# The second layer's key projection made in the last steps of the first attention, and expert results in six lanes

**Profile.** How to read it: one execution, slowest core, us unless ns; L and a number is a source line. 1 busy time by engine, 2 the same in 40 slices (tenths; PEclk the granted TensorE clock), 3 DMA queues, 4 the chain that set the end, 5 groups by cost and what they waited for, 6 DMA issues and landing times. The chain is left out here.

```text
span 896.4 us, 13107 instructions
## 1 busy us (share of the span) xinstructions
PE 830.5 (93%) x4337; PEld 698.0 (78%) x4337; DVE 654.3 (73%) x1285; ACT 396.9 (44%) x1010; POOL 431.7 (48%) x386
## 2 busy tenths in 40 slices
PE   5889999999999999999999999987989999899980
PEld 4778888888888888888888888766878687678860
DVE  4888788867778867778876788774372667799975
ACT  4744244334335324424434424344124536788970
POOL 5488558336347535436633633402020148777730
PEclk9999999999999999999999999999999969899995
DMA  8401102001101101101300120007100678899607
GB/s 330 167 1 64 55 1 107 12 1 48 72 1 58 59 0 47 71 1 42 122 0 0 51 90 1 1 1 289 58 12 1 264 263 285 285 307 353 230 35 283
DMA packets 25946, 91.13 MB, mean 102 GB/s; under 512 B 6577, under 2 KB 7089, under 8 KB 18849
## 3 DMA queue, kind: packets, MB, share of 16 engines
q1 hardware_dynamic: 19744, 81.00, 24.3%
q0 software_dynamic: 6144, 9.46, 3.0%
HBM read 86.23 MB, written 14.68 MB: 113 GB/s over the span
## 5 line engine op out<-in xcount | busy, mean ns | idle before, releaser
L370 POOL TENSOR_TENSOR qT<-straight,turned 128x512 f32<-128x512 f32 x64 | 83.1, 1300 | 141.5 <-DVE turned L594 141.3
L478 ACT ACTIVATE probs<-bank,negmax 128x128 f32<-128x128 f32 x256 | 90.7, 366 | 136.1 <-DVE negmax L605 136.1
L594 DVE TENSOR_TENSOR turned<-bank,sinT 64x512 f32<-64x512 f32 x160 | 110.2, 689 | 2.2
L129 PE MATMUL bank<-wo_hi,oT_hi 128*128 128x512 f32 x256 | 100.5, 393 | 6.2 <-DVE oT_lo L618 6.2
L129 PE MATMUL bank<-xT_hi,wq_hi 128*128 128x512 f32 x256 | 104.4, 408 | 2.0 <-DVE xT_lo L105 2.0
L131 PE MATMUL bank<-xT_hi,wq_lo 128*128 128x512 f32 x256 | 100.2, 391 | 0.0
L131 PE MATMUL bank<-wo_hi,oT_lo 128*128 128x512 f32 x256 | 99.8, 390 | 0.0
L130 PE MATMUL bank<-wo_lo,oT_hi 128*128 128x512 f32 x256 | 99.8, 390 | 0.0
L130 PE MATMUL bank<-xT_lo,wq_hi 128*128 128x512 f32 x256 | 99.6, 389 | 0.0
L485 ACT ACTIVATE pT_hi<-bank 128x512 fp32r<-128x512 f32 x64 | 38.3, 599 | 128.0 <-PE bank L763 128.0
L592 DVE TENSOR_TENSOR straight<-bank,cosT 128x512 f32<-128x512 f32 x80 | 55.3, 691 | 40.5 <-PE bank L131 36.6
(11 more groups left out here) (229 smaller groups left out, 2079.8 us busy)
## 6 DMA issues: line engine op xcount, KB each, us to landing
ring<-in_ew SPq DMA_DIRECT2D x28, 1024.0 KB, 8.5
raw_big<-in_wq SPq DMA_DIRECT2D x8, 1024.0 KB, 4.7
raw_big<-in_wo SPq DMA_DIRECT2D x8, 1024.0 KB, 4.8
early_w<-in_ew SPq DMA_DIRECT2D x8, 1024.0 KB, 9.1
ring<-picked SPq DMA_DIRECT2D x8, 512.0 KB, 7.3
raw_k<-in_wk SPq DMA_DIRECT2D x8, 256.0 KB, 5.0
ctx_raw<-in_ctxT SPq DMA_DIRECT2D x4, 512.0 KB, 5.9
raw_v<-in_wv SPq DMA_DIRECT2D x8, 256.0 KB, 5.0
```

Of the source, the lines that this page charges most:

```text
L129: nc.tensor.matmul(out_, hi, r_hi, start=start, stop=False)
L370: nc.gpsimd.tensor_tensor(dst, straight[:, k, :], turned[:, k, :], ALU.add).then_inc(rope_sum, 1)
L478: ex = nc.scalar.activation(probs[:, u % 2, h, :], bank_scores[u % 2][:, h * S:(h + 1) * S], ACT.Exp, bias=negmax[:, u % UNITS, h:h + 1], ...
L594: last = nc.vector.tensor_tensor(turned[dst, k, :], bank[src, :], sinT[src, tok], ALU.mult)
```

**Old kernel.**

| | before |
|---|---|
| time, median of 3 runs | 898.7 us (898.57 to 900.42) |
| the profiled execution's own time, and its span | 898.27 us, 896.4 us |
| PE busy over the span | 830.5 us (93%) |
| DVE, POOL, ACT busy | 654.3, 431.7, 396.9 us |
| PE, DVE, ACT, POOL busy in 580 to 610 us (last steps of the first attention) | 21.9, 22.1, 10.8, 2.8 us |
| the same in 620 to 650 us (linear layer and keys) | 30.0, 12.7, 7.1, 0.0 us |
| mean granted TensorE clock, 610 to 620 us | 0.83 |

**Task.**

```python
x = x + jnp.tanh(g_xattn[0]) * _L0_xattn_ref(_layernorm(x), ctx_4096, ctx_4096, ...)   # 32 heads, 8 key heads, rotary, Wo
x = x + jnp.tanh(g_ffn[0])   * _L0_ffn_ref(_layernorm(x), L0_ffn_W_q, ...)             # one dequantized 512x512 linear
x = x + jnp.tanh(g_xattn[1]) * _L1_xattn_ref(_layernorm(x), ctx_4096, ...)             # one head of 512
x = x + jnp.tanh(g_ffn[1])   * _L1_ffn_ref(_layernorm(x), ...)                         # 32 experts, top 2
# x and ctx_4096: (8, 128, 512) float32

# in _L1_xattn_ref
Q = jnp.einsum('btx,dx->btd', text, Wq) + bq
K = jnp.einsum('bpx,dx->bpd', features, Wk) + bk     # depends on ctx_4096 and weights only
scores = jnp.einsum('btd,bpd->btp', Q, K) * scale
```

**Change tried.** The keys' projections 0 to 6 leave the second block. They are put, one a step, into steps 4 to 7 of head 7 and the three draining steps; projection 7 stays, at the head of the second block. Their weights (already loaded in the first block before) are split there, in step 3 to 6 of head 7. The parked weight of the linear layer is read back in the first block instead of the second, which needs other places for many tiles. The output projection of a step with such a projection now comes after `attend`, as in the steps that have a projection of their own. The second block's forward products follow each other without keys between them. The expert results have six lanes in place of four.

```diff
+            EARLY_STEPS = {(KVH - 1, step): step - 4 for step in (4, 5, 6, 7)} | {(KVH, step): step + 4 for step in range(3)}
+            CHUNK_OF_STEP = {3: 0, 4: 1, 5: 2, 6: 3}
...
+                    sp.wait_ge(rope_mul, KVH * ITEMS)
+                    sp.dma_start(weight[:, :, :], w_parked).then_inc(f_words, 16)
...
+                    def key_weights_rest(c):
+                        pool.wait_ge(wo_lo_s, KVH * GR)
+                        pool.wait_ge(g_whi, c + 1)
+                        nc.gpsimd.tensor_tensor(w_lo[:, :, columns(c)], loaded[:, :, columns(c)],
+                                                w_hi[:, :, columns(c)].bitcast(F32), ALU.subtract).then_inc(g_wlo, 1)
...
+                            if isinstance(g, int) and g == KVH - 1 and step in CHUNK_OF_STEP:
+                                key_weights_rest(CHUNK_OF_STEP[step])
...
+                    def key_weights_upper():
+                        act.wait_ge(g_in[0], 16)
+                        act.wait_ge(v_mm, 2 * KVH)
+                        for c in range(KC):
+                            nc.scalar.activation(w_hi[:, :, columns(c)], loaded[:, :, columns(c)], ACT.Copy).then_inc(g_whi, 1)
...
+                            if isinstance(g, int) and g == KVH - 1 and step == 3:
+                                key_weights_upper()
+                            if early_item(g, step) is not None:
+                                keep_key(early_item(g, step))
...
+                    def project_key(i):
+                        _, c, half = item(i)
+                        pe.wait_ge(g_wlo, c + 1)
+                        if i < 2:
+                            pe.wait_ge(rope_mul, KVH * ITEMS)
+                        elif i in (4, 5):
+                            pe.wait_ge(exp_done, KVH * UNITS - 5 + i)
+                        else:
+                            pe.wait_ge(g_kept, i - 1)
+                        for k in range(KC):
+                            mm = product(item_bank(i), w_hi[:, k, columns(c)], w_lo[:, k, columns(c)],
+                                         cT_hi[:, k, half_of(half)], cT_lo[:, k, half_of(half)], k == 0, k == KC - 1)
+                        mm.then_inc(g_mm, 1)
...
                             if u is not None:
                                 score(g, u)
+                            early = early_item(g, step)
+                            if early is not None:
+                                project_key(early)
...
-                            if att is not None and items:
+                            if att is not None and (items or early is not None):
                                 attend(g, odd, att)
                             if out_unit is not None:
                                 project_out(g, out_unit)
...
-        result = loaded
+        RESULTS = 6
...
-                project(0)
-                norm_turn(pe, 1, 4, xn)
-                norm_turn(pe, 1, 5, xn)
-                project(1)
                 pe.wait_ge(f_words, 48)
                 for c in range(KC):
                     for r in range(KC):
                         mm = nc.tensor.transpose(psum[4 + c][:, r * P:(r + 1) * P], weight[:, r, c * P:(c + 1) * P], ident[:, :])
                     mm.then_inc(f_turned, 1)
+                project(2 * KC - 1)
+                norm_turn(pe, 1, 4, xn)
+                norm_turn(pe, 1, 5, xn)
+                forward(0)
                 norm_turn(pe, 1, 6, xn)
                 norm_turn(pe, 1, 7, xn)
-                project(2)
-                project(3)
-                forward(0)
-                project(4)
                 forward(1)
-                project(5)
                 forward(2)
-                project(6)
                 forward(3)
-                project(7)
```

More of the change, by code:

```diff
@@ L138, in program @@
         shift = sb("shift", [P, NB])
+        b1 = sb("l1_bias", [P, 2, KC])
         offset_of = {}
@@ L154, in over, with columns, half_of, item @@
         def over(under, name, shape, dt=F32, skip=0):
+            offset_of.setdefault(name, offset_of[under] + skip)
             return nc.alloc_sbuf_tensor_at(name, shape, dt, offset=offset_of[under] + skip)
+        g_bias = sem("g_in_bias")
+        g_whi, g_wlo, g_mm, g_kept = (sem(f"g_{n}") for n in ("whi", "wlo", "mm", "kept"))
+        def columns(c):
+            return slice(c * P, (c + 1) * P)
+        def half_of(n):
+            return slice(n * (T // 2), (n + 1) * (T // 2))
+        def item(i):
+            return (0, i // 2, i % 2) if i < 2 * KC else (1, i % KC, i // KC - 2)
+        def item_bank(i):
+            return psum[i % 2 if i < 4 else 2 + i % 2][:, :]
         with ExitStack() as phaseA:
@@ L161, in program @@
             SECOND_KEYS = 5
-            cosT = sb("cosT", [P, T], ctx=phaseA)
+            cosT = kept("cosT", [P, T], ctx=phaseA)
             sinT = sb("sinT", [P, T], ctx=phaseA)
-            raw_big = sb("raw_big", [P, 4 * 512], ctx=phaseA)
+            raw_big = kept("raw_big", [P, 4 * 512], ctx=phaseA)
             raw_k = sb("raw_k", [P, KC, D], ctx=phaseA)
@@ L168, in program @@
             wk_hi, wk_lo = (sb(f"wk_{n}", [P, KC, D], F32R, phaseA) for n in ("hi", "lo"))
-            wv_hi, wv_lo = (sb(f"wv_{n}", [P, KC, 2 * D], F32R, phaseA) for n in ("hi", "lo"))
+            wv_hi, wv_lo = (kept(f"wv_{n}", [P, KC, 2 * D], F32R, phaseA) for n in ("hi", "lo"))
             wo_hi, wo_lo = (kept(f"wo_{n}", [P, GR, E], F32R, phaseA) for n in ("hi", "lo"))
@@ L173, in program @@
             qT = kept("qT", [P, 2, GR, HALF], ctx=phaseA)
-            straight = sb("straight", [P, 2, 512], ctx=phaseA)
+            straight = kept("straight", [P, 2, 512], ctx=phaseA)
             turned = sb("turned", [P, 2, 512], ctx=phaseA)
@@ L195, in program @@
             wmask_raw, wmask_float = (over("wo_lo", f"wmask_{n}", [P, KC, E], dt) for n, dt in (("raw", I32), ("float", F32)))
-            xn_ffn = over("wq_hi", "xn_ffn", [P, NB // 2, E])
+            xn_ffn = over("straight", "xn_ffn", [P, NB // 2, E])
+            weight = over("cosT", "weight", [P, KC, E])
+            w_lo = over("raw_big", "l1_w_lo", [P, KC, E], F32R)
+            w_hi = over("wv_hi", "l1_w_hi", [P, KC, E], F32R)
+            k1 = over("wq_hi", "l1_k", [P, KC, T])
             raw_v1 = over("oT_lo", "raw_v1", [P, KC, D])
@@ L252, in opened, with early_item @@
                 return isinstance(g, int) and g == 0 and item == SECOND_KEYS
+            def early_item(g, step):
+                return EARLY_STEPS.get((g, step)) if isinstance(g, int) else None
             def late_values(g, step):
@@ L312, in _ @@
                         sp.dma_start(dst[:], a[src]).then_inc(f_small, 16)
+                    sp.dma_start(b1[:, :, :], a["b1"]).then_inc(g_bias, 16)
                     sp.dma_start(loaded[:, :, :].bitcast(I32), a["wint"]).then_inc(f_words, 16)
@@ L330, in _ @@
                     load_queries(KVH - 1)
-                    load_out(KVH - 1)
                     sp.wait_ge(f_small, 16 * 4)
                     sp.dma_start(loaded[:, :, :], a["wk1"]).then_inc(g_in[0], 16)
+                    load_out(KVH - 1)
+                    sp.wait_ge(rope_mul, KVH * ITEMS)
+                    sp.dma_start(weight[:, :, :], w_parked).then_inc(f_words, 16)
                 @block.gpsimd
@@ L496, in values_upper, with keep_key @@
                                              ACT.Copy).then_inc(v_hi_s, 1)
+                    def key_weights_upper():
[3 more added lines that the diff above has]
+                            nc.scalar.activation(w_hi[:, :, columns(c)], loaded[:, :, columns(c)], ACT.Copy).then_inc(g_whi, 1)
+                    def keep_key(i):
+                        _, c, half = item(i)
+                        if i == 0:
+                            act.wait_ge(g_bias, 16)
+                            act.wait_ge(proj_mm, KVH * ITEMS)
+                        act.wait_ge(g_mm, i + 1)
+                        nc.scalar.activation(k1[:, c, half_of(half)], item_bank(i), ACT.Identity, bias=b1[:, 0, c:c + 1]).then_inc(g_kept, 1)
                     def group(g, odd):
@@ L641, in group @@
                                 item_products(g, item)
-                            if attend is not None and items:
+                            full = items or early_item(g, step) is not None
+                            if attend is not None and full:
                                 out_rest(g, attend)
@@ L649, in group @@
                                 add_out(g, out_unit)
-                            if attend is not None and not items:
+                            if attend is not None and not full:
                                 out_rest(g, attend)
@@ L659, in group @@
                                     norm_rstd(dve, 2, HALVES[0])
+                                    dve.wait_ge(rope_sum, KVH * ITEMS)
                                     for t in HALVES[0]:
@@ L798, in group @@
                                 project_out(g, out_unit)
```

(70 more changed lines are left out.)

**Outcome.** New time over old: 0.9826, so faster.

The changed kernel takes 883.44 us (median of 6 runs, 882.28 to 886.54), the kernel before 899.31 us (6 runs, 898.56 to 900.42): ratio 0.9826, 95% interval 0.9811 to 0.9842.

The account below looks back on a forecast made before the run. TensorE was taken to set the pace nearly everywhere, so the gain is its idle time filled: 5.5 - 1 + 2 + 1.2 + 1.5 - 0.5 = 8.7 us, giving 890.0 us, range 885.5 to 895.5.

Parts of the forecast that it names:

- Filling the waits: Last steps of the first attention: a 2.7 us projection ahead of each of six TensorE waits, 6.2 us, saves 5.5 us.
- the first projection's weights: Last steps of the first attention: the first moved projection may wait for weights split only one step before, minus 1 us.
- the change is worth the TensorE idle time that it fills: Whole kernel: gain is TensorE idle time filled, not matmuls moved, as each projection costs 2.7 us in either place.
- The head of the second block: Second block's start: no weight split first, so about 2 us of the 4.96 us gap goes, plus 1.2 us of clock.
- 1.2 us of clock: First projection after the gap, 4.41 us at low clock: fuller pipeline before and shorter gap save 1.2 of 1.7 us.
- Six lanes: Expert results: one 4.0 us ScalarE wait for a result's DMA goes, 1.7 us felt directly by TensorE; saves 1.5 us.
- What was to be lost: Second block's closely packed forwards: VectorE's normalisation and additions lengthen the 2.5 us wait for turned tiles' rest, minus 0.5 us.
- The strongest way to a slower kernel: Packed forwards: VectorE lags, low clock returns, eight forwards cost 1.7 us more each, 13.6 us, about 904 us; slower 0.05.

**Why the prediction was right in its direction and too small in its size.**

**The main cause.** The gain comes from stops of TensorE that are gone, in the stretch up to the first query projection and in the expert stage. With the parts put on one after another the medians fall from 899.3 us (before) to 895.96 us (six lanes alone), 890.39 us (also the key weights split and the linear layer's weight read back in the first block), and 883.44 us (also the projections moved into the last steps of the attention): 3.4, 5.6 and 7.0 us. The sum of the prediction had 1.5 us, 3.2 us and 4.0 us for them (the last with its 0.5 us of loss): all three parts were right in direction and too small. The move of the projections is the largest part. With them back in the second block and all else kept, six waits for VectorE's rest of the attention output, 6.2 us, were there again and the kernel took 7.0 us more.

**Filling the waits: right in mechanism, too small.** The prediction counted 5.5 us for the six waits less 1 us for the first projection's weights. The waits all went, 6.2 us, and the wait for the weights was 1.7 us: 4.5 us, as the sum had it, but by luck, as two misses of 0.7 us cancel. The step that failed is "the change is worth the TensorE idle time that it fills". It took the idle time that the profile lists before an instruction (its wait row) as the whole cost of a stop. With the projections back in the second block, two steps with a wait row of 1.08 and 0.91 us took 6.12 and 5.94 us, and a step of the same matmuls without a wait 4.78 us: the stops cost 1.34 and 1.16 us, some 0.25 us above their rows. A 128x512 matmul takes 0.39 us in the rows and the next starts 0.23 us after it; the scores, the last work before these stops, have a row of 1.06 us, and work that need not wait starts 0.81 us after they do. At a stop this rest, 0.25 us, is not overlapped. Between the kernels with the projections in the one and in the other place, the same matmuls were busy 1.7 us less, beside 5.2 us less idle time (4.5 us of it as above, and 0.6 us of the wait for the turned tiles' rest); six stops of 0.25 us are 1.5 us of the 1.7 us.

The Trainium skill, in "TensorE: Matmul & The Clock Gate" (section "Step-by-step: what each phase is for"), says that the drain of one matmul overlaps the fill of the next. This trace agrees: 0.23 us from start to start against 0.39 us for one.

**The head of the second block: right, too small.** Counted were 2 us of a 4.96 us gap and 1.2 us of clock. The gap fell by 2.8 us, to 2.16 us, the same with and without moved projections; what is left is put down to TensorE's sequencer, and its cause stays open. The first projection after the gap had taken 4.41 us in the kernel before, at a mean clock of 0.62, and 5.06 us in it with six lanes; after the shorter gap, with the projections back in the second block, it took 2.81 us. The gap and this projection are 5.0 of the 5.6 us by which the early split and read made that kernel faster than the one with six lanes alone; the split and the read were not tried apart. The prediction gave part of this to the fuller pipeline before the gap. Yet in the kernel with the projections back, those steps were as empty as ever and the clock stayed at 1.00: the shorter gap was enough in that trace. The kernel with the projections back and the attention product ahead of the output projection had the same gap of 2.16 us and a mean clock of 0.61 after it, with 8.1 us of waits in the six steps before, so the gap alone doesn't settle it.

**Six lanes: the term most off in proportion.** 1.5 us were counted, from the 1.7 us in which TensorE was seen to wait for a result's copy. With six lanes alone, the stretch from the first expert product to the far rows fell from 55.98 to 50.44 us, and with four lanes in the changed kernel it was 54.62 instead of 50.40 us. Here the step that failed is that the price of ScalarE's wait was read from the one stop that bears its name. ScalarE works in order, so while it stood for the first result's DMA it neither copied tokens nor split weights. In the kernel before (ScalarE's copies of the first and the fifth result, the DMA of the first, TensorE's stops):

```profile
744.78 0.60 ACT L1233 ACTIVATE loaded<-bank 128x512 f32<-128x512 f32 x1 [1.50 <-PE bank L131]
762.96 0.60 ACT L1233 ACTIVATE loaded<-bank 128x512 f32<-128x512 f32 x1 [3.96 <-DMA picked<-loaded,place_row]
```

```profile
755.49 7.38 DMA picked<-loaded,place_row
```

```profile
755.54 0.66 PE L1716 MATMUL bank<-ident,words 128*128 128x128 f32 x4 [0.75 <-DMA words<-xn_rows,place_token]
...
763.81 0.47 PE L1701 MATMUL bank<-eb,combT 96*128 96x512 f32 x1 [1.19 <-issue]
...
766.57 0.79 PE L129 MATMUL bank<-cT_hi,xT_hi 128*128 128x512 f32 x1 [1.74 <-ACT loaded L1233]
```

The stops of 1.19 and 1.74 us follow from ScalarE's wait (759.00 to 762.96), though only the last bears its name: the first of them ended 0.1 us after the copy that came next on ScalarE (763.45 to 763.71). Behind them the next expert product took 5.29 us at a clock of 0.50 where 2.85 us is usual, 2.4 us more: 5.4 us together. The stop of 0.75 us, for tokens, ended before ScalarE's wait began, so it is not the lanes' doing, and it didn't return with four lanes in the changed kernel. Of the stretch's 4.2 to 5.5 us, the medians keep 3.0 to 3.4 us; the spread of the runs, some 2 us either way, doesn't allow more to be said.

The lane was held so long for a reason that the prediction did not look at. The copy ended at 745.38 us, but GpSimd issued the DMA only at 755.49 us, 10.1 us later, after the router's weights and five gathers of tokens; then it took 7.4 us to land. The fifth result stood ready 14 us after the first. By an estimate from these rows, a DMA issued right behind the copy would have landed at 752.8 us, in time for four lanes; no run tries that.

**What was to be lost: wrong sign.** The prediction expected VectorE to fall behind the closely packed forward products, for 0.5 us. The wait for the turned tiles' rest went from 2.5 to 1.8 us. The strongest way to a slower kernel, that pauses there bring back the low clock, didn't happen either: the clock was 1.00 through the whole stretch of the forward products, whose only wait was this one.

**Given back, and open.** From the first query projection to the first expert product the changed kernel takes 1.6 us more. The five other traces, of the change and of the four kernels with parts of it, take 76.2 to 77.6 us there, and the one of the kernel before 74.6 us. It is busy time (69.41 us before, 70.98 after) and not waits: in the router the granted clock was 0.50 for 17.0 us in the kernel before (721.1 to 738.1 us) and for 20.4 us in the change (707.4 to 727.8 us). Since six lanes alone and the moved parts with four lanes both have the longer stretch, no part of the change can be named, and with one trace of the kernel before it may be chance.

**What to carry to other kernels.**

Work that depends on nothing near it is worth moving into steps where the busiest engine stops often and briefly, and each stop is worth more than its wait row: compare the length of a step with and without it. A wait of an engine that works in order for a DMA is a wait of all that stands behind it; count the bottleneck's stops in the stretch, under whatever name, and the clock after them. Before a buffer is taken again, put the whole time that it is held against the time of one turn through the buffers: here 8 to 10 us until GpSimd issued the DMA and 7 to 9 us until it landed, some 17 us, against four slots of some 3.5 us before, and six now. By these numbers the landing time alone would have fitted.

**What the runs showed of the hardware.**

The granted clock after a stop was not set by that stop alone. Windows of TensorE (busy, clock, DMA share, GB/s), first the kernel before, then it with six lanes, then the changed kernel with the projections back in the second block. The first line of each is the work right after the stop at the head of the second block, 4.96 us in the first two and 2.16 us in the third:

```profile
611.92:616.33 4.41, 4.41 (x12) 0.62 0.78 298
662.31:667.11 4.80, 4.80 (x16) 0.64 0.00 0
```

```profile
613.07:617.50 4.43, 4.43 (x10) 0.50 0.92 295
664.10:667.40 3.30, 3.30 (x17) 1.00 0.00 0
```

```profile
609.35:613.70 4.35, 4.35 (x23) 1.00 0.75 154
658.15:661.45 3.30, 3.30 (x16) 1.00 0.00 0
```

The second line of each is the same piece of work after the same stop of 2.07 us. It runs partly at the lower of the two levels, 1.2 GHz, in the first trace (4.80 us) and at 2.4 GHz in the others (3.30 us), though the first two kernels do not differ there. So 1.5 us in one trace is not to be put down to a change of the code.

The indirect DMA of the first expert slot's 128x512 result, 256 KB at most (rows without a token are left out), took 7.4 us from issue to landing in the kernel before and 9.0 us in the change with four lanes, while all DMAs of the core together moved about 290 GB/s (291 and 294 GB/s over the two expert stretches). The Trainium skill, in "DMA: Bandwidth & Descriptors" (section "Anatomy of one DMA — SWDGE (gpsimd) path"), gives a fit of 2.0 us plus the bytes over 436 GB/s, which makes an estimate of 2.6 us at most here. These two DMAs took some three times as long, and the measurement decides.
